# Dilated attention of a decoder: three stack buffers, values of the next batch projected among a batch's units, maxima over 22 of 28 steps

**Profile.** The page is one execution under the profiler, slowest core; times in us unless marked ns, Lnnn a source line. Parts: engine busy times, 40 slices in busy tenths (PEclk is TensorE's granted clock), DMA queues, the critical chain, the costliest instruction groups (busy, mean ns, idle before and its releaser), DMA issues. The chain is left out here.

```text
span 1796.4 us, 28703 instructions
## 1 busy us (share of the span) xinstructions
PE 1452.8 (81%) x9626; PEld 865.3 (48%) x9655; DVE 899.3 (50%) x2074; ACT 559.6 (31%) x1061; POOL 272.0 (15%) x236
## 2 busy tenths in 40 slices
PE   7597978689983079999964468998989959899997
PEld 4266656446553067878743341342434224444544
DVE  2455545133335545445457657675756043636353
ACT  2022322311123333333331320454545721212121
POOL 0000000000007723333046210000000010000000
PEclk9588989889995589999976675898989989999999
DMA  4914040020406735445133056123220040000000
GB/s 151 162 65 48 5 45 1 6 90 12 158 0 192 276 117 149 137 136 147 53 120 99 24 82 101 72 24 37 31 30 1 1 191 1 12 0 12 0 12 12
DMA packets 69648, 126.25 MB, mean 70 GB/s; under 512 B 8561, under 2 KB 52538, under 8 KB 68282
## 3 DMA queue, kind: packets, MB, share of 16 engines
q1 hardware_dynamic: 60730, 111.45, 24.9%
q0 software_dynamic: 3072, 8.39, 1.4%
q10 hardware_dynamic: 5760, 5.25, 0.8%
HBM read 86.72 MB, written 38.01 MB: 69 GB/s over the span
## 5 line engine op out<-in xcount | busy, mean ns | idle before, releaser
L2256 DVE CUSTOM_DVE_ANT_0 c_masked<-c_bank,c_masks 128x512 f32<-128x512 f32 x256 | 165.5, 689 | 74.6 <-PE c_bank L2132 74.0
L2232 ACT ACTIVATE c_probs<-c_score 128x512 f32<-128x512 f32 x256 | 145.6, 602 | 109.6 <-PE c_score L2161 102.7
L1395 PE MATMUL e_h<-e_xh,m_wh 128*128 128x128 f16 x640 | 129.1, 225 | 0.0
L1395 PE MATMUL e_h<-e_xl,m_wh 128*128 128x128 f16 x640 | 126.6, 221 | 0.0
L1395 PE MATMUL e_h<-e_xh,m_wl 128*128 128x128 f16 x640 | 126.4, 221 | 0.0
L2132 PE MATMUL c_bank<-c_ks,c_qs 65*128 65x512 f16 x256 | 113.0, 447 | 7.6 <-PEq L47 5.6
L2449 DVE CAST f_high<-f_hf 128x512 bf16<-128x512 f32 x96 | 44.4, 463 | 144.7 <-ACT f_hf L2430 143.6
L1447 ACT ACTIVATE e_hf<-e_h,e_b_in 128x128 f32<-128x128 f32 x320 | 91.3, 369 | 75.3 <-PE e_h L1395 75.2
L640 DVE TENSOR_REDUCE a_mx<-a_bank 128x4 f16<-128x512 f32 (+2 forms) x192 | 82.3, 466 | 60.3 <-PE a_bank L485 58.1
L2160 PE MATMUL c_score<-c_masks,ident 128*128 128x512 f16 x256 | 101.0, 395 | 10.6 <-DMA c_ks<-k_parts 9.9
L1406 PE MATMUL e_y<-m_wh,e_hh 128*128 x320 | 89.8, 280 | 19.7 <-issue 15.0
(11 more groups left out here) (368 smaller groups left out, 2976.7 us busy)
## 6 DMA issues: line engine op xcount, KB each, us to landing
g_raw<-in_moe_w SPq DMA_DIRECT2D x32, 512.0 KB, 4.8
e_raw<-in_ffn_w SPq DMA_DIRECT2D x32, 352.0 KB, 3.3
ffn_high<-e_raw_high SPq DMA_DIRECT2D x32, 176.0 KB, 1.9
ffn_low<-e_raw_low SPq DMA_DIRECT2D x32, 176.0 KB, 1.9
f_wl<-ffn_low SPq DMA_DIRECT2D x1, 5632.0 KB, 22.8
x_slots<-x_zeros SPq DMA_DIRECT2D x1, 5120.0 KB, 17.7
e_xt<-x_slots SPq DMA_DIRECT2D x40, 128.0 KB, 2.0
y_slots<-e_y ACTq DMA_DIRECT2D x40, 128.0 KB, 3.4
```

The costliest lines, as they stand in the source:

```text
L1395: last = pe.matmul(hb[half * GROUPS + g][:, n * P:(n + 1) * P], weights(ws, base + (c * HID + hc * P), P), xs[:, half, c * P:(c + 1) * P], ...
L2232: act.activation(probs[:, n % 2, h, :], score[p % SCORE_BANKS][:, :], ACT.Exp).then_inc(exp_done.sem, 1)
L2256: dve.tensor_tensor_reduce(masked[:, u % 2, :], banks[u % MAX_BANKS][:, :], mask_q[:, t, :], 1.0, MASKED, ALU.add, ALU.max, mx[:, t, h:h + ...
```

**Starting point.**

- median of 3 runs: 1807.14 us (1805.42 to 1807.44)
- profiled execution, its own time: 1799.26 us
- its span in the trace: 1796.4 us
- TensorE busy: 1452.8 us (81%)
- VectorE busy: 899.3 us (50%)
- ScalarE busy: 559.6 us (31%)
- GpSimd busy: 272.0 us (15%)
- mean granted TensorE clock: 0.873 of full

**Reference program.**

```python
SEGMENTS = ((128, 1), (256, 2), (512, 4))
qkv = x @ c_attn_w + c_attn_b
qx, kx, vx = jnp.split(qkv, 3, axis=-1)
...
qg = q[:, hh, pos]      # every r-th token of a segment of w, offset = head % r
scores = jnp.where(causal, jnp.einsum('bhsid,bhsjd->bhsij', qg, kg), lowest)
m = scores.max(-1, keepdims=True)
p = jnp.exp(scores - m)
o = jnp.einsum('bhsij,bhsjd->bhsid', p, vg) / p.sum(-1, keepdims=True)
...
y = (wts[..., None] * O).sum(0) / wts.sum(0)[..., None]    # branches, weighed by their log-sum-exp
x = _layernorm(x + y @ o_w + o_b)
```

**Change tried.** Loops over batches are written out. The first stage also projects the values of batch 0 and stores them, widened with ones, to DRAM; from there 9 DMAs load them in the layouts of the three branches. It loads the stacks of batches 0 and 1 before its last stores. The attention runs one sequence of steps, one unit each: scores, maxima of the next batch (28 units in the first 22 steps of a batch), and the weighted values of three steps before; output projection, normalization and transposes stand at fixed later steps. The values of the next batch are projected at steps 18 and 20, stored, and loaded. A third pair of stack buffers lies partly in the place of the context tensor, which is loaded later. The exponential takes one unit and not two, and the normalization is applied by ScalarE in place.

```diff
--- before.py
+++ after.py
...
+    def __init__(self, ctx, nc, tag, q_dram, k_dram, buffers):
+        self.tag, self.buffers, self.q, self.kk = tag, buffers, [], []
+        self.loaded = [Signal(ctx, nc, f"{tag}_stack_loaded{n}", self.LOADS) for n in range(buffers)]
+        self.edges = [ctx.semaphore(f"{tag}_stack_edges{n}") for n in range(buffers)]
...
+    def load(self, sp, i, n=None):
+        n = i % self.buffers if n is None else n
         for part in range(PARTS):
             rows = slice(part * DH, (part + 1) * DH)
-            for dst, src, which in ((self.q[half], self.q_dram, part // 2), (self.kk[half], self.k_dram, part % 2)):
+            for dst, src, which in ((self.q[n], self.q_dram, part // 2), (self.kk[n], self.k_dram, part % 2)):
                 s = src[which].rearrange("(d h) t -> d h t", h=H)
-                sp.dma_start(dst[rows, :, :], s[:, :, batch_cols(i)]).then_inc(self.loaded[half].sem, 16)
-    def wait_loaded(self, eng, i, half):
-        eng.wait_ge(self.loaded[half].sem, (i - half) * (self.LOADS // 2) + self.LOADS)
+                sp.dma_start(dst[rows, :, :], s[:, :, batch_cols(i)]).then_inc(self.loaded[n].sem, 16)
...
+class Values:
+    LOADS = 16 * 9
+    def __init__(self, ctx, nc, dram):
+        self.dram = dram
+        self.ve = [ctx.enter_context(nc.sbuf_tensor(f"a_ve{n}", [P, BLOCKS, H, 2 * DH], F32)) for n in range(2)]
+        self.wide = ctx.enter_context(nc.sbuf_tensor("a_v_wide", [P, TILES, H, 2 * DH], F32))
+        self.stored = [ctx.semaphore(f"a_v_stored{n}") for n in range(B)]
+        self.loaded = [ctx.semaphore(f"a_v_loaded{n}") for n in range(B)]
+    def store(self, sp, i):
+        rows = self.dram[i * SEQ:(i + 1) * SEQ, :, :]
+        sp.dma_start(rows.rearrange("(t p) h d -> p t h d", p=P), self.wide[:, :, :, :]).then_inc(self.stored[i], 16)
+    def load(self, sp, i):
+        ve, done = self.ve[i % 2], self.loaded[i]
+        rows = self.dram[i * SEQ:(i + 1) * SEQ, :, :]
+        sp.wait_ge(self.stored[i], 16)
+        sp.dma_start(ve[:, 0:TILES, :, :], rows.rearrange("(j p) h d -> p j h d", p=P)).then_inc(done, 16)
+        for j in (4, 5):
+            for odd in range(2):
+                heads = slice(8 * odd, 8 * odd + 8)
+                src = rows[(j - 4) * 256:(j - 3) * 256, heads, :].rearrange("(p two) h d -> two p h d", two=2)[odd]
+                sp.dma_start(ve[:, j, heads, :], src).then_inc(done, 16)
+        for q in range(4):
+            heads = slice(head_slot(q), head_slot(q) + 4)
+            src = rows[:, heads, :].rearrange("(p four) h d -> four p h d", four=4)[q]
+            sp.dma_start(ve[:, 6, heads, :], src).then_inc(done, 16)
...
+def first_projection(nc, k, wq, wk, wv, bias, bv, q_dram, k_dram, stacks, values):
...
+                for t in range(TILES if i == 0 else 0):
+                    tok = slice(t * P, (t + 1) * P)
+                    for c in range(KD):
+                        last = pe.matmul(pv[t][:, 0:D], k["xT"][:, c, tok], wv[:, c, :], start=(c == 0), stop=(c == KD - 1))
+                    last.then_inc(v_done, 1)
...
+            for half in (0, 2, 1):
+                stacks.set_edges(sp, k["edges"], half)
+            store(0)
+            sp.wait_ge(stored[0].sem, stored[0].at(0, 16 * 2 * NM))
+            stacks.load(sp, 0)
+            sp.wait_ge(ones_set, TILES)
+            sp.wait_ge(v_kept, TILES)
+            values.store(sp, 0)
+            store(1)
+            values.load(sp, 0)
+            sp.wait_ge(stored[1].sem, stored[1].at(0, 16 * 2 * NM))
+            stacks.load(sp, 1)
+            store(2)
+            store(3)
+            for n in range(2):
+                sp.wait_ge(stored[n].sem, stored[n].at(1, 16 * 2 * NM))
...
+PROBS = 5
+WEIGH_LATER = 3
+SCORE_BANKS = 3
+UNITS = QUADS * BLOCKS
+MAX_STEPS = 22
+def quad_step(g, later):
+    return BLOCKS * g + BLOCKS - 1 + WEIGH_LATER + later
+KEEP_AT = {quad_step(g, 1): g for g in range(QUADS)}
+TURN_U_AT = {quad_step(g, 2): g for g in range(QUADS)}
+DIVIDE_AT = {quad_step(g, 3): g for g in range(QUADS)}
+TURN_Y_AT = {quad_step(1, 6): 0, quad_step(3, 4): 1}
+KEEP_Y_AT = {quad_step(1, 7): 0, quad_step(3, 5): 1}
+OUT_AT = {quad_step(3, 6): 0, quad_step(3, 8): 1}
+ADD_AT = {quad_step(3, 7): 0, quad_step(3, 9): 1}
+APPLY_AT = quad_step(3, 12)
+TURN_X_AT = {quad_step(3, 13): 0, quad_step(3, 15): 1}
+KEEP_X_AT = {quad_step(3, 14): 0, quad_step(3, 16): 1}
+FIRST_BRANCHES_AT, KEEP_FIRST_AT, LAST_BRANCH_AT = MAX_STEPS, MAX_STEPS + 1, MAX_STEPS + 2
+VALUES_AT = {18: 0, 20: 1}
+KEEP_VALUES_AT = {19: 0, 21: 1}
+LAST_STEP = (B - 1) * UNITS + max(KEEP_X_AT)
...
+def max_units(s):
+    i, u = s // UNITS + 1, s % UNITS
+    if i >= B or u >= MAX_STEPS:
+        return []
+    return [(i, n) for n in range(UNITS * u // MAX_STEPS, UNITS * (u + 1) // MAX_STEPS)]
...
+            stacks.load(sp, 2)
+            sp.dma_start(k["x"][:, :, :], w["x"]).then_inc(x_loaded, 16)
+            for i in range(B):
                 sp.wait_ge(m_best.sem, m_best.at(i, 2))
-                sp.dma_start(stacks.q[half][MAX_ROW:ROWS, :, :], mt[:, :]).then_inc(m_row[half].sem, 16)
-            stacks.load(sp, 1, 1)
-            sp.dma_start(k["x"][:, :, :], w["x"]).then_inc(x_loaded, 16)
-            sp.dma_start(k["ctxT"][:, :, :], w["ctxT"]).then_inc(ctx_loaded, 16)
-            row(0, 0)
-            with sp.Fori(0, B // 2 - 1) as two:
-                for half in range(2):
-                    row(two * 2 + (half + 1), 1 - half)
-                    sp.wait_ge(t_done.sem, t_done.at(two * 2 + half, NB))
-                    stacks.load(sp, two * 2 + (half + 2), half)
-            row(B - 1, 1)
+                sp.dma_start(stacks.q[i % 3][MAX_ROW:ROWS, :, :], mt[:, :]).then_inc(m_row[i % 2].sem, 16)
+                if i == 1:
+                    sp.wait_ge(t_done.sem, t_done.at(0, UNITS))
+                    stacks.load(sp, 3)
+                if i == 2:
+                    sp.wait_ge(t_done.sem, t_done.at(1, UNITS))
+                    sp.dma_start(k["ctxT"][:, :, :], w["ctxT"]).then_inc(ctx_loaded, 16)
+                if i < B - 1:
+                    sp.wait_ge(v_kept.sem, v_kept.at(i, TILES))
+                    values.store(sp, i + 1)
+                    if i >= 1:
+                        sp.wait_ge(exp_read.sem, exp_read.at(i - 1, UNITS))
+                    values.load(sp, i + 1)
             sp.wait_ge(ctx_loaded, 16)
...
-            def values(i):
-                pe.wait_ge(xb_ready.sem, i + 1)
-                wh = wv[:, :, :].rearrange("p c (h d) -> p c h d", d=DH)
-                for s in range(TILES):
-                    bank = v_banks[s % 2]
-                    if s < 2:
-                        pe.wait_ge(m_best.sem, m_best.at(i, s + 1))
-                    else:
-                        pe.wait_ge(v_kept.sem, v_kept.at(i, s - 1))
-                    for cols, first, step, at in ((block_columns(s, 0), 0, 1, 0),
-                                                  (block_columns(4 + s // 2, s % 2), s % 2, 2, D),
-                                                  (block_columns(6, s), s, 4, D + D // 2)):
-                        for c in range(KD):
-                            last = pe.matmul(bank[:, at:at + D // step], xb[:, c, cols], wh[:, c, first::step, :],
-                                             start=(c == 0), stop=(c == KD - 1), skip_group_check=True)
-                    last.then_inc(v_done.sem, 1)
...
-            def turn(i, half, first, last):
-                pe.wait_ge(m_row[half].sem, (i - half) * 8 + 16)
-                pe.wait_ge(v_kept.sem, v_kept.at(i, TILES))
-                for p in range(NB + 1):
-                    if not last and p == FIRST_STEP:
-                        stacks.wait_loaded(pe, i + 1, 1 - half)
-                    units = [] if last else share(NA, p, FIRST_STEP, NB + 1)
-                    for n in range(2):
-                        if p < NB:
-                            scores(i, half, p, n)
-                        for u in units[:1]:
-                            maximum(i + 1, 1 - half, u)
-                        units = units[1:]
-                    if p == 1:
-                        if not first:
-                            norm.tensor(pe, i - 1, (u_bank, misc))
-                        norm.wait_finished(pe, i, 1)
-                    if p >= 1:
-                        weighted(i, p - 1)
-                    for u in units:
-                        maximum(i + 1, 1 - half, u)
-                    if p == TURN_BACK:
-                        tail.tensor_turn_y(pe, i, 0)
-                    if p in INVERT:
-                        tail.tensor_turn_u(pe, i, INVERT[p])
-                tail.tensor_turn_u(pe, i, QUADS - 1)
-                if not last:
-                    turn_maxima(i + 1, (0, 1))
-                    turn_maxima(i + 1, (2,))
-                tail.tensor_turn_y(pe, i, 1)
-                if not last:
-                    values(i + 1)
-                tail.tensor_out(pe, i)
```

(255 more changed lines are left out.)

322 lines of the change are left out of this document (166 added, 156 removed).

**Effect.** About level: a run takes 0.47% more time than it did.

The changed kernel takes 1809.76 us (median of 17 runs, 1803.6 to 1819.25) against 1802.55 us of the kernel before (17 runs): the two medians differ by 7.2 us, and the ratio of the runs is 1.0047, 95% interval 1.0033 to 1.0061, some 8.5 us slower. The profiled executions differ by a little more, 1808.6 against 1796.4 us of span.

A forecast was written before the change was run, and what follows sets the result against it. TensorE was taken to bound the attention within batches, DMA the first stage and batch starts. Terms of +16, +6 and +2 us summed to +24, shaded to +17: 1824 us, range 1778 to 1846.

The forecast's parts named there:

- a sum of 24: Whole kernel: 16 us for the later first units, 6 for the boundaries less saved values, 2 for the stage's end.
- The main cause: First stage: second stack and first values moved ahead of its last stores; first units begin some 16 to 20 us later, net.
- some 6 for that: Batch 0, between its maxima and its units: saves about 10 us, less about 4 for an unhidden row of maxima.
- The step that failed: Three batch boundaries: row of maxima behind 2.75 MB of values, TensorE stands some 14 us each, 42 in all, before 21.
- The sum was then shaded: Whole forecast: +24 us shaded to 17, since packets of 2 KB may move faster than those of 1 KB.
- idle time of no named cause: Old kernel's batch boundaries: TensorE idle 8 to 9 us at each of the first two, some 4 at the third, 21.
- the values were to save 15 us of TensorE: Three later batches: values projected once instead of in three layouts need about half, saving some 15 us.
- 6 slower: Batch boundaries: TensorE stands 42 us where it stood 21; with 15 us saved on values that is +6.
- The end was to add 2 us: End of the stage: one longer chain through a single bank adds 2 us.
- The other side, named at 1775 us: Batch boundaries: values land within the last steps, boundaries close, batches run at TensorE's pace, about 1775 us; faster had 0.31.

**Why the prediction was right in its direction and wrong in its size.**

It forecast 17 us more (1824 us, by a sum of 24); the kernel became 0.47% slower, some 8.5 us.

**The main cause, right:** the new order of the first stage puts a second stack (2 MB), and the store and the load of the first values, ahead of its last stores, and the stage ends only when these have landed. The first maxima start at 89.8 us and not at 67.5. With the second stack alone loaded after the stage (and the third one and x behind the first row of maxima) the changed kernel took 1794.0 us, 0.9959 of the kernel before; with the second stack alone loaded early, the old kernel took 1817.0 us, 1.0094 of it. This one load is more than the whole loss. The forecast put the start of the first units 16 us later, and 13.7 were measured (122.9 against 109.3 us): of the 22.3 us by which the maxima start later 8.6 come back up to the first scores, where batch 0 no longer makes its values; the forecast had counted some 6 for that.

**The step that failed:** the boundaries between batches. The forecast let the row of maxima wait for 2.75 MB of values at 118 to 179 GB/s, 14 us at each of three boundaries, 42 in all. The place of the wait was right, its size was not: the scores waited 6.7, 5.2 and 4.5 us, 16.4 in all. The rates were not those of the values: 118 was read from a stretch full of stack loads, and 179 is the mean of one in which the DMA engines were busy 0.43 of the time. Stack loads go at 118 GB/s, the values at 366:

```profile
182.00:186.00 4.00, 4.00 (x34) 2.09 (x33) 1.38 (x2) 0.60 (x1) 0.00 (x0) 0.50 1.13 118
302.00:306.00 4.00, 0.46 (x9) 0.16 (x8) 0.00 (x0) 0.60 (x1) 0.00 (x0) 0.75 1.03 366
```

(columns: stretch, length, busy us and count of TensorE, its loads, VectorE, ScalarE and GpSimd, granted clock, DMA share, GB/s; the first holds the load of a stack, the second that of values, both at a full DMA share). At 366 GB/s the 2.75 MB take 7.9 us and not 15 to 23; with two landings of 2.1 us and less the 8 us of units that hide it, as the forecast reckoned, that leaves some 4 us a boundary, an estimate that fits the 4.5 to 6.7 measured. The sum was then shaded because packets of 2 KB might move faster than packets of 1 KB. That was the right direction for a wrong reason: the stores of the first stage have rows of 1 KB, as the stack loads have, and run at 363 GB/s in the kernel before:

```profile
60.00:65.00 5.00, 0.00 (x0) 0.00 (x0) 0.00 (x0) 0.00 (x0) 0.00 (x0) 0.50 1.09 363
```

and at 372 in the changed kernel:

```profile
82.00:86.00 4.00, 0.00 (x0) 0.00 (x0) 0.00 (x0) 0.00 (x0) 0.00 (x0) 0.50 1.09 372
```

What is different about a stack load is that each DMA writes 16 partitions, where the others move 128. The Trainium skill, "DMA: Bandwidth & Descriptors", section "Rules for kernel authors", asks for 128 partitions and at least 1 MiB in a DMA for the highest bandwidth; these rows agree on the partitions, while stores of 128 KB each were fast without the size. That the partitions are the reason was not tried by itself. The direction of the transfer differs in the stores, but not in the values' loads, which come from DRAM as the stacks do.

**What it missed:** the stand of the old kernel at two of its boundaries (8.1 us each) was a wait for a stack, because two buffers let the load start only after the last scores of a batch. The third buffer removes it, and the forecast counted it as idle time of no named cause. And each stand has a second price. After 4.5 to 6.7 us of standing TensorE ran at half clock (granted 0.50, 1.2 GHz) for 11 to 13 us, where the old kernel was back at full clock after about 5. That is about 6 us of lost work: batch 2 took 59.7 us, waits not counted, and 53.7 where the row went out ahead of the values' load and the clock stayed full. So the gain that the third buffer brings is turned into a new wait: with the row issued ahead of the values' load, and nothing else changed, the kernel took 1787.8 us, 0.9915 of the kernel before.

**Smaller terms:** the values were to save 15 us of TensorE over three batches. They take 11.7 us for three batches where the old form took 9.5 for each, so 16.7 are saved: right. From the first scores of batch 0 to those of batch 3 the change is 9.4 us faster, where the forecast had it 6 slower. That adds up: the waits for the row (16.4 us) stand for those for a stack (16.3), 16.7 us of values are saved, and the longer time at half clock after two stands (13 us each and not 5) takes back about 8, an estimate from these lengths. The end was to add 2 us and adds 7: the last batch runs its first 11 us at half clock, where the old kernel has some 7 us of it (from first scores to the last copy of sums 40.7 us and not 37.2), and the chain after it is 3.5 us longer (27.6 against 24.1 us to the next stage's first product), in which the second half of the output projection waits 1.4 us for the single bank, and the transposes 6.0 us for the normalization, now on ScalarE (3.3 us before, on VectorE). These two are read from the traces alone; no run isolates them. So of the terms 16, 6 and 2 the traces show 13.7, -9.4 and 7.1, 11.3 in all; that 17 lies nearer to the measured 8.5 than 24 does is owed to the shading, whose reason does not hold for these transfers.

**The other side, named at 1775 us** (the values land within the last steps and the boundaries close), is near in its number by luck. With the two loads after the first stage and the row ahead of the values the kernel took 1770.1 us, 0.9854 of the kernel before; but a good part of that is the first stage's cost, which that forecast left in place, and at the boundaries the weighted values still wait 7.9 us in all. The written-out order is no loss; the place of a few DMAs in one queue was.

**What to carry to other kernels.**

A stage that ends when its stores have landed pays, once the DMA engines are full, for the transfers that stand ahead of them in the queue, needed or not: put loads for later behind the last store. The small transfer that the next step waits for goes ahead of the large one that is needed a few steps later, and in program order too, since the engine that issues the DMAs holds back everything behind it while it waits for a landing (here a row that was ready was issued 5.3 us late). And price each transfer by the rate of its own kind in a stretch where it runs alone, not by the mean of a full queue.

**What the hardware showed that was not expected.**

At the same share of busy DMA engines the loads of stacks (256 KB into 16 partitions, rows of 1 KB) moved 118 GB/s and the stores (128 KB from 128 partitions, rows of 1 KB) 363 to 372, a factor of three: the busy share does not tell a fast transfer from a slow one. The Trainium skill, "DMA: Bandwidth & Descriptors", section "Queues, rings and completion order", says that on each DMA engine descriptors are consumed in ring order. This trace fits it: the row of 16 KB needed 4.0 us to land behind the values' load at the first boundary, and 2.1 us (median) alone in the kernel before, as again when it was issued ahead of that load.

After the stands in the changed kernel TensorE's clock stayed at half for 11 to 13 us although the records show it busy all the while (4.00 of 4 us); in the kernel before, after longer stands of 8.1 us, for about 5 us, and about 5 us as well after stands of 2.9 and 4.2 us when the row was issued ahead of the values' load. After the long stand at the end of the first stage the whole first pass of maxima ran at half clock in both kernels, over 30 us, in the changed one at 3.90 to 4.00 of 4 us busy for its first 24. Why the clock rose sooner in some places than in others is not settled by these runs.
